# The stretch between two attentions goes by halves of the tokens, and the second half's query columns move into the first unit of scores

## What was changed

FFN product, x2, moments, root, norm, turn, projection, split and spread of attention 1's queries are done for half 1 and then for half 0, each half in 128-column tiles of its own. The norm becomes a subtraction on VectorE and, once the root is there, a scaling on ScalarE. The scores start when half 1's columns of tiles 0 and 1 are there. Half 0's spread runs on TensorE inside the first unit, where four matmuls of zeros stood, and its two column copies on ScalarE, before the split of w2 and the first exponential. The second unit waits for all columns (`qa_sb` at 5). The split of w1's third quarter moves earlier on ScalarE, and the fourth quarter's to just before the copies of xd. Some counts of zero matmuls change. Semaphore counts follow; they are left out below.

```diff
-WARM = {'load': 22, 'ctx': 4, 'main_k': 2, 'columns': 3, 'max': 4, 'divide': 3, 'on': 2, 'x1': 3, 'stats': 7, 'stats1': 3, 'root': 4, 'fp6': 3,
-        'xd': 3, 'x2': 4, 'turned': 3, 'main_q': 7, 'last': 8}
+WARM = {'load': 22, 'ctx': 4, 'main_k': 2, 'columns': 2, 'max': 4, 'divide': 3, 'on': 2, 'x1': 3, 'stats': 7, 'stats1': 5, 'root': 3, 'fp6': 3,
+        'xd': 2, 'x2': 2, 'turned': 3, 'main_q': 4, 'last': 8}
...
-        TURNED_BV, BIASES = bank(6), [bank(6, 0, 128), bank(2, S, 128)]
+        TURNED_BV, BIASES = bank(6), [bank(6, 0, 128), bank(4, S, 128)]
         TURN = {0: {1: bank(2, 0, 128), 0: bank(7, 0, 128)}, 1: {1: bank(7, 0, 128), 0: bank(1, 0, 128)}}
         Y = {0: {1: bank(0, 0, 128), 0: bank(1, 0, 128)}, 1: {1: bank(5, 0, 128), 0: bank(6, 0, 128)}}
-        FFN = (bank(2, 0, 128), bank(5, 0, 128))
+        FFN = (bank(3, 0, 128), bank(4, 0, 128))
+        TURNED_XD = (bank(2, 0, 128), bank(7, 0, 128))
+        TURNED_XN = (bank(3, 128, 128), bank(7, 0, 128))
+        MAIN_Q = (bank(7, S, 128), bank(2, 0, 128))
+        COLUMN_Q = {1: (bank(0), bank(6)), 0: (bank(5), bank(6, S))}
...
+            def query_rows(q):
+                for t in range(NT):
+                    pe.matmul(half(COLUMN_Q[q][t // 2], t % 2), place[:, 2], ones_r[:, 0:128], start=(q, t) in ((1, 0), (1, 2), (0, 0)),
+                              stop=False, skip_group_check=True)
+            def query_spread(part, rows_of, q, wait, stop):
+                pe.wait_ge(s[wait], 3 - q)
+                for t in range(NT):
+                    last = pe.matmul(half(COLUMN_Q[q][t // 2], t % 2), part[:, t], half(rows_of, q), start=False, stop=stop,
+                                     skip_group_check=True)
+                    if stop:
+                        last.then_inc(s["q_col"], 1)
+            def project_query(q):
+                pe.wait_ge(s["wnat_q1"], 1)
+                pe.wait_ge(s["normedT_sb"], 3 - q)
+                pe.matmul(MAIN_Q[q], wnat["q", 1][:], half(xnT[1], q), start=True, stop=True, skip_group_check=True).then_inc(s["q_ps"], 1)
+            def turn_query(q):
+                pe.wait_ge(s["normed_y"], 2 - q)
+                pe.transpose(TURNED_XN[q], xn["lny"][:, q], ident).then_inc(s["normedT_ps"], 1)
...
                     pe.wait_ge(s["qa_sb"], 2)
-                if n == 0:
-                    keep_warm("max", bank(6) if l == 0 else bank(5))
+                if (l, n) == (0, 0):
+                    keep_warm("max", bank(6))
+                if (l, n) == (1, 0):
+                    pe.wait_ge(s["lo_q"], 3)
+                    pe.wait_ge(s["qa_sb"], 3)
+                    query_spread(spread_hi["q"], hi["q"], 0, "hi_q", False)
+                    query_spread(spread_lo["q"], lo["q"], 0, "lo_q", True)
                 if (l, n) == (0, 0):
                     pe.wait_ge(s["bv_sb"], 2)
...
             keep_warm("fp6", MAIN)
-            stack_rows("q", 1, (0, 1))
+            pe.wait_ge(s["v1_sb"], 4)
+            query_rows(1)
             pe.wait_ge(s["chain_step"], QUANT_STEPS + 14)
-            keep_warm("fp6", MAIN)
-            pe.wait_ge(s["xd_sb"], 2)
-            turn(TURNED, lambda qt: xd[:, qt * NB:qt * NB + NB].rearrange("p n k -> p (n k)")).then_inc(s["xdT_ps"], 1)
+            keep_warm("fp6", bank(1))
+            for k, q in enumerate((1, 0)):
+                pe.wait_ge(s["xd_sb"], k + 1)
+                pe.transpose(TURNED_XD[q], xd[:, q * NB:q * NB + NB].rearrange("p n k -> p (n k)"), ident).then_inc(s["xdT_ps"], 1)
             pe.wait_ge(s["wdT_sb"], 1)
-            pe.wait_ge(s["v1_sb"], 4)
-            keep_warm("xd", bank(6))
-            pe.wait_ge(s["xdT_sb"], 1)
-            for qt in range(2):
-                pe.matmul(FFN[qt], half(xdT, qt), wdT[:], start=True, stop=True, skip_group_check=True).then_inc(s["ffn_ps"], 1)
-            keep_warm("x2", bank(6))
-            pe.wait_ge(s["x2_sb"], 2)
-            stack_rows("q", 1, (2, 3))
+            pe.wait_ge(s["ks_sb"], 3)
+            keep_warm("xd", bank(1))
+            for k, q in enumerate((1, 0)):
+                pe.wait_ge(s["xdT_sb"], k + 1)
+                pe.matmul(FFN[q], half(xdT, q), wdT[:], start=True, stop=True, skip_group_check=True).then_inc(s["ffn_ps"], 1)
+            query_rows(0)
+            keep_warm("x2", bank(1))
+            pe.wait_ge(s["x2_sb"], 1)
             pe.wait_ge(s["qo1_in"], 16)
             bias_of_output(1)
-            keep_warm("stats1", bank(5))
+            keep_warm("stats1", bank(1))
             pe.wait_ge(s["ln_rstd"], 3)
-            keep_warm("root", bank(5))
-            turn_normed("lny", TURNED)
-            keep_warm("turned", bank(5))
-            pe.wait_ge(s["qo1_in"], 16)
-            pe.wait_ge(s["normedT_sb"], 2)
-            project("q", 1, MAIN, xnT[1])
-            keep_warm("main_q", bank(5))
-            pe.wait_ge(s["hi_q"], 2)
-            spread_high("q", range(NT))
-            pe.wait_ge(s["lo_q"], 2)
-            spread_low("q", 1, range(NT))
-            keep_warm("columns", bank(2))
+            keep_warm("root", bank(1))
+            turn_query(1)
+            keep_warm("turned", bank(1))
+            project_query(1)
+            keep_warm("main_q", bank(1))
+            turn_query(0)
+            query_spread(spread_hi["q"], hi["q"], 1, "hi_q", False)
+            project_query(0)
+            query_spread(spread_lo["q"], lo["q"], 1, "lo_q", True)
+            keep_warm("columns", bank(1))
             first_columns(1)
             for m in range(2):
                 for j in range(2):
                     query_score(1, 0, j, m)
             pe.wait_ge(s["ks_sb"], 3)
...
-            def query_columns(l):
-                copy(qs[l][:, 0], COLUMN["q"][0], "q_col", 4 * l + 1, "qa_sb")
-                copy(qs[l][:, 2:4].rearrange("p t q -> p (t q)"), bank(6, 0, 512), "q_col", 4 * l + 4, "qa_sb")
+            def query_columns():
+                copy(qs[0][:, 0], COLUMN["q"][0], "q_col", 1, "qa_sb")
+                copy(qs[0][:, 2:4].rearrange("p t q -> p (t q)"), bank(6, 0, 512), "q_col", 4, "qa_sb")
+            def query_half(q, p):
+                copy(qs[1][:, 2 * p:2 * p + 2, q * 128:q * 128 + 128], COLUMN_Q[q][p].rearrange("p (t q) -> p t q", t=2),
+                     "q_col", 4 * (2 - q) + 2 * p + 2, "qa_sb")
+            def turned_query(q):
+                copy(half(xnT[1], q), TURNED_XN[q], "normedT_ps", 3 - q, "normedT_sb")
+            def high_query(q):
+                act.wait_ge(s["q_ps"], 3 - q)
+                act.activation(half(hi["q"], q), MAIN_Q[q], ACT.Identity, bias=bias("q", 1)).then_inc(s["hi_q"], 1)
+            def normed_query(q):
+                act.wait_ge(s["ln_rstd"], 4 - q)
+                act.wait_ge(s["centred_y"], 2 - q)
+                act.activation(xn["lny"][:, q], xn["lny"][:, q], ACT.Copy, scale=rstd["lny"][:, q:q + 1]).then_inc(s["normed_y"], 1)
             def exp_unit(l, n):
...
             high_part("k", 1, KMAIN[1])
             copy(wdT[:], bank(4, 0, 128), "wdT_ps", 1, "wdT_sb", scale=0.125)
+            split_high(w1h, w1raw, 2, "w1_in1", 16, "w1h_sb")
             act.wait_ge(s["left_k1"], 1)
...
             for p in range(2):
                 key_columns(1, p)
-            copy(xdT[:], TURNED, "xdT_ps", 1, "xdT_sb", scale=0.125)
-            for k in (2, 3):
-                split_high(w1h, w1raw, k, "w1_in1", 16, "w1h_sb")
+            split_high(w1h, w1raw, 3, "w1_in1", 16, "w1h_sb")
+            for k, q in enumerate((1, 0)):
+                copy(half(xdT, q), TURNED_XD[q], "xdT_ps", k + 1, "xdT_sb", scale=0.125)
             split_high(w2h, w2raw, 0, "w2_in", 16, "w2h_sb")
-            copy(xnT[1][:], TURNED, "normedT_ps", 2, "normedT_sb")
-            high_part("q", 1, MAIN)
-            query_columns(1)
+            normed_query(1)
+            turned_query(1)
+            normed_query(0)
+            high_query(1)
+            turned_query(0)
+            high_query(0)
+            query_half(1, 1)
+            for p in range(2):
+                query_half(0, p)
             split_high(w2h, w2raw, 1, "w2_in", 16, "w2h_sb")
...
-            def query_column(l):
-                dve.wait_ge(s["q_col"], 4 * l + 2)
-                dve.tensor_copy(qs[l][:, 1], COLUMN["q"][1]).then_inc(s["qd_sb"], 1)
+            def query_column():
+                dve.wait_ge(s["q_col"], 2)
+                dve.tensor_copy(qs[0][:, 1], COLUMN["q"][1]).then_inc(s["qd_sb"], 1)
+            def low_query(q):
+                dve.wait_ge(s["hi_q"], 3 - q)
+                dve.scalar_tensor_tensor(half(lo["q"], q), MAIN_Q[q], bias("q", 1), half(hi["q"], q).bitcast(F32),
+                                         ALU.add, ALU.subtract).then_inc(s["lo_q"], 1)
+            def query_rest(q):
+                dve.wait_ge(s["ffn_ps"], 2 - q)
+                dve.scalar_tensor_tensor(x2[:, q], FFN[q], groot[:, q:q + 1], x1[:, q], ALU.mult, ALU.add).then_inc(s["x2_sb"], 1)
```

(102 more changed lines are left out.)

## The program it belongs to

```python
x = x + tanh(g_xattn[0]) * attention0(layernorm(x), ctx)          # softmax with a block mask
x = x + tanh(g_ffn[0])   * ffn0(layernorm(x))                     # both operands rounded to fp6 blocks of 32
x = x + tanh(g_xattn[1]) * attention1(layernorm(x), ctx, side, mask)   # softmax, bias and padding by key
x = x + tanh(g_ffn[1])   * moe(x)                                 # 8 experts, top 2, then a layernorm
...
q = tgt @ Wq_w.T + Wq_b                                           # attention1
k, v = split(mem @ Wkv_w.T + Wkv_b)
scores = q @ k.T / sqrt(8) + attn_bias + pad
out = softmax(scores) @ v @ out_w.T + out_b
```

## The kernel as it stood

| | before |
|---|---|
| time, median of 3 (range) | 98.28 us (98.22 to 98.42) |
| the profiled execution | 98.55 us, of which the span of its slowest core is 96.8 us |
| spans of the 8 cores | 95.5 to 96.8 us |
| granted TensorE clock, mean of each core | 0.988 to 1.000 |
| busy share of the span: PE, DVE, ACT, POOL | 91%, 66%, 59%, 46% |

### Its profile

One profiled execution on the slowest core, in us unless ns is written; L12 is line 12 of the kernel. 1 busy time (PEld: TensorE's weight loads), 2 busy tenths in 40 slices (PEclk: granted clock), 3 DMA queues, 4 the chain that ended last, 5 costly groups with the idle time before them and its releaser, 6 DMA issues. The chain is left out here.

```text
span 96.8 us, 2384 instructions; the slowest of 8 cores (95.5 to 96.8 us)
## 1 busy us (share of the span) xinstructions
PE 87.9 (91%) x926; PEld 78.0 (81%) x926; DVE 63.5 (66%) x176; ACT 57.3 (59%) x133; POOL 45.0 (46%) x71
## 2 busy tenths in 40 slices
PE   5998999999999788999999998989999999999910
PEld 5985988888979666887879885869999999998910
DVE  5824348899469946339987504643899788798570
ACT  3333375796443949357899462228986998886000
POOL 4799899894100432069999990140000033300620
PEclk9999999999999999999999999999999999999995
DMA  1899999998100000000000000000000000000001
GB/s 23 197 212 302 290 314 328 326 332 308 54 0 10 3 0 0 0 0 0 0 7 0 7 0 0 0 0 0 7 0 0 0 0 0 7 3 0 0 0 54
DMA packets 2671, 6.74 MB, mean 70 GB/s; under 512 B 719, under 2 KB 1616, under 8 KB 2276
## 3 DMA queue, kind: packets, MB, share of 16 engines
q1 hardware_dynamic: 2308, 6.32, 21.9%
q10 hardware_dynamic: 288, 0.19, 0.8%
q0 software_dynamic: 64, 0.08, 0.3%
HBM read 6.46 MB, written 0.13 MB: 68 GB/s over the span
## 5 line engine op out<-in xcount | busy, mean ns | idle before, releaser
L272 PE MATMUL BK<-zeros 128*128 128x256 f32 x102 | 19.3, 327 | 2.4 <-DVE zeros L1001 1.2
L865 DVE TENSOR_REDUCE mxs<-BK 128x2 fp32r<-128x512 f32 (+1 forms) x28 | 17.6, 684 | 5.2 <-PE BK L332 2.9
L272 PEld LDWEIGHTS BK<-zeros 128*128 128x128 f32 x102 | 15.7, 220 | 3.1 <-DVE zeros L1001 1.2
L708 ACT ACTIVATE P<-BK 128x512 f32<-128x512 f32 (+1 forms) x28 | 14.2, 579 | 3.4 <-PE BK L378 3.3
L729 ACT ACTIVATE P<-BK,late 128x256 f32<-128x256 f32 x32 | 12.5, 478 | 1.7 <-PE BK L466 1.7
L988 DVE TENSOR_TENSOR stacks_sb<-P,stacks_sb 128x512 fp32r<-128x512 f32 x16 | 10.9, 691 | 1.6 <-ACT stacks_sb L735 1.2
L1111 POOL TENSOR_TENSOR w1l<-w1raw,w1h 128x1024 fp32r<-128x1024 f32 x4 | 9.4, 2374 | 3.4 <-DVE lo_q L851 3.4
L357 PE MATMUL BK<-stacks_sb 32*128 32x128 f32 (+1 forms) x112 | 9.5, 282 | 0.1
L482 PE MATMUL BK<-stacks_sb,w2h 128*128 128x256 f32 x32 | 9.5, 297 | 0.1
L1111 POOL TENSOR_TENSOR w2l<-w2raw,w2h 128x1024 fp32r<-128x1024 f32 x4 | 9.4, 2387 | 0.0
L462 PE MATMUL BK<-hi_k,w1h 128*128 128x256 f32 x32 | 9.2, 287 | 0.1
(11 more groups left out here) (221 smaller groups left out, 203.7 us busy)
## 6 DMA issues: line engine op xcount, KB each, us to landing
w1raw<-in_w SPq DMA_DIRECT2D x2, 1024.0 KB, 11.3
w2raw<-in_w SPq DMA_DIRECT2D x1, 2048.0 KB, 18.4
late<-in_late SPq DMA_DIRECT2D x1, 472.0 KB, 7.1
wkv<-in_kv SPq DMA_DIRECT2D x1, 320.0 KB, 9.6
wqo<-in_qo SPq DMA_DIRECT2D x1, 320.0 KB, 10.3
wkv<-in_kv SPq DMA_DIRECT2D x1, 256.0 KB, 5.5
wqo<-in_qo SPq DMA_DIRECT2D x1, 256.0 KB, 6.5
cin<-in_ctx ACTq DMA_DIRECT2D x1, 128.0 KB, 3.3
```

The costliest lines, as they stand in the source:

```text
L272: pe.matmul(dst, zeros[:, 0:128], zeros[:], start=start, stop=True, skip_group_check=True)
L708: act.activation(P[:, at:at + len(ts) * w], bank(kbank(2 * n + j), 0, len(ts) * w), ACT.Exp, scale=SCALE).then_inc(s["exp_sb"], 1)
L865: dve.tensor_reduce(mxs[l][:, q, at:at + len(ts)], BK[:, QBANKS[l][n][j]].rearrange("p (h k) -> p h k", k=keys), AX, ALU.max).then_inc(s[" ...
```

## Expected

A serial chain was taken to bind up to attention 1's first scores (1.85 us earlier), then ScalarE; the sixth exponential 0.6 us earlier leaves about 0.55 us of gain, hence 97.7 us, range 97.1 to 98.3.

## On the chip

Run time went down by 0.61%.

The changed kernel takes 97.63 us (median of 6 runs, 97.50 to 98.08) against 98.25 us before in the same comparison (98.1 to 98.5). The ratio is 0.9939, 95% interval 0.9915 to 0.9963: 0.6 us faster.

The account below looks back on a forecast made before the run.

Parts of the forecast that it names:

- The total: Whole kernel: predicted 97.7 us, range 97.1 to 98.3; chance 0.74 of faster by over 0.2%.
- a serial chain binds up to the first scores, and ScalarE from there: From FFN product to attention 1's first scores engines wait in turn; then ScalarE, idle only 0.43 us until the sixth exponential.
- Half 1's residual 0.7 us earlier: After the FFN product: one turn, one 128-column copy and one product suffice, residual at 35.6 instead of 36.32 us.
- First scores 1.85 us earlier: Attention 1's first scores at about 41.1 us instead of 42.97, through 128-column steps and a shorter norm.
- No earlier first exponential: ScalarE before attention 1's exponentials: copies from 42.7 (0.9 us), then split (1.05); first exponential near 44.7, hardly before 44.84.
- Sixth exponential 0.6 us earlier by running back to back: ScalarE in attention 1: exponentials without idle time put the sixth near 48.8 us, 0.6 us earlier than before.
- What follows keeps its pace: After the sixth exponential: weighing and mixture keep their pace, so the whole gains about 0.55 us.
- The other side: Half 0's copies 1.1 us later, exponentials from near 45.8, TensorE waits until 49.9, kernel 98.75 us; chance of slower 0.14.

## Afterwards

### Why the prediction was right, and where its steps missed

**The main cause.** The kernel is 0.6 us faster (ratio 0.9939) since attention 1's first scores start 1.35 us earlier and ScalarE therefore no longer waits 0.43 us between the first exponentials; no more than that arrives, because ScalarE does half 0's column copies and a split of w2 (the write of the high part of a quarter of that weight) before the first exponential. Four runs show it. With half 0's spread back ahead of the first scores, the halving kept and seven matmuls of zeros in TensorE's gaps, the first scores came 11.90 us after the keys' low part, as late as before the change (11.86), and the kernel took 98.24 us (ratio 0.9992): halving the chain without the late columns is worth nothing. With the split moved into ScalarE's idle time ahead of the copies it took 97.06 us (0.9856), though the first scores started no earlier; the same move in the kernel before brought nothing (1.0004). With one more ScalarE copy of 0.52 us ahead of the first exponential, and five matmuls of zeros to keep TensorE's clock, it took 98.18 us (0.9996), and the residual after attention 1 came 0.51 us later. Late columns without the halved chain, the moved splits of w1 and the new counts of zeros were not tried by themselves.

**The total.** I said 97.7 us, range 97.1 to 98.3; it is 97.63.

**That a serial chain binds up to the first scores, and ScalarE from there**: in the kernel before the chain bound further, up to the first exponentials. ScalarE waited 0.63 us for TensorE before the first and 0.43 us before the third, and moving the split away there changed no mark. In the changed kernel the chain binds up to half 0's columns (ScalarE is idle for 1.71 us before it can copy them); from there ScalarE does.

**Half 1's residual 0.7 us earlier**: it was 0.42 (4.80 against 5.22 us after the keys' low part). The first turn came 0.20 us earlier (34.15 - 30.68 against 34.77 - 31.10), since it needs the rounded values of one half only; the rounding to fp6 ahead of it is unchanged. The smaller turn and the smaller copy added 0.1 each. I mis-sized this term by 0.3.

**First scores 1.85 us earlier**: they were 1.35. Of the missing 0.5 us, 0.3 are those above. The rest lies between the residual and the first scores, where I gave one sum and priced no step: they lie 5.71 us apart (before 6.65), and I had 5.5. ScalarE's passes show how little a halved step saves. The high part took 0.37 us for 128 columns and 0.47 for 256, so half the columns took off 0.10 us; the new scaling by the root took 0.40, the plain copy 0.28. The Trainium skill, "ScalarE: Activation LUTs", section "What ACT_TABLE_LOAD costs", gives 186 ns and 0.833 ns for each element of a row, 93 ns more for each operand that is a pointer to one value for each partition. The traces agree: an estimate by these figures gives 293 ns for the plain half copy (measured 0.28 us) and 386 ns for a half pass with one such pointer (0.40 and 0.37 us).

**No earlier first exponential**: right, 13.78 against 13.72 us, but partly by luck, as errors cancelled. Half 0's copies began 12.29 us after the low part, where I had them at 11.6: 0.5 of the 0.7 us is the lateness of the first scores. But they held ScalarE for 0.54 us, not the 0.9 that I took from a row whose second copy had 512 columns, and the split held it for 0.95, not 1.05. Had the two taken my 1.95 us, the first exponential would have come 0.46 us later, and I estimate from the run with the extra copy, where 0.52 us in this place cost 0.5 at the end, that about 0.1 us of the gain would have been left.

**Sixth exponential 0.6 us earlier by running back to back**: right; TensorE's last wait came 0.55 us earlier, 0.43 of it the idle time that vanished. The first four exponentials take 2.06 us from end to end, before 2.65.

**What follows keeps its pace**: right; the residual after attention 1 is 0.55 us earlier as well.

**The other side**, the copies another 1.1 us late and 98.75 us, happened in part: the copies came 0.7 us later than my forecast, and shorter copies made up for most of it. Its size was fair: 0.52 us of extra work in that place cost 0.5 us.

**What the prediction did not see** is TensorE's clock: two small edits of the changed kernel lost it and cost 4 to 6 us. The last section has the numbers.

### What to carry to other kernels

When a serial chain is shortened, ask which engine takes over at its end and how full its list is from there; in this kernel a head start of 1.35 us was worth 0.6 us, little more than the 0.43 us of idle time that ScalarE lost. Work that no engine waits for yet (here a weight split of 1.06 us) belongs in the gap ahead of the critical instructions, and its place has to be looked at again after every change of the chain: the same move was worth 0.0 before the change and 0.8% after it. Halving a pass on ScalarE saves only its columns, not its fixed part: 0.47 us became 0.37.

### What the runs showed of the hardware that was not expected

Short stops of TensorE went with a clock that was halved for long. With half 0's spread moved ahead of the first scores, TensorE's matmuls stood still for 0.39 us, ran for 1.9 us and stood still for 0.39 us again, as its timeline on core 0 shows:

```profile
41.54 0.63 PE L307 MATMUL BK<-hi_q,w2l 128*128 128x128 f32 x4 [0.39 <-ACT stacks_sb L720]
...
43.84 1.28 PE L412 MATMUL BK<-neg,mxs 128*128 128x256 f32 x4 [0.39 <-DVE mxs L946]
```

The granted clock of core 0 then fell from 1.0 to 0.5 (from 2.4 to 1.2 GHz) at about 44.6 us and stayed there until about 58, though TensorE was busy without a break from 46 to 58 (4.00 of 4.00 us in three windows). Six of the eight cores fell in that execution, and it cost 5.7 us (103.99 against 98.24 with seven matmuls of zeros in the gaps). The Trainium skill, "TensorE: Matmul & The Clock Gate", section "What's actually happening", says that the clock is throttled by default and that activity releases the throttle. The trace agrees in that the clock fell after the two stops and came back after unbroken work, and that zeros in the gaps kept it.

The extra ScalarE copy did the same: TensorE stood still for 0.62 us for an exponential, and the kernel took 102.24 us in the profiled execution, against 98.18 us with five matmuls of zeros placed there. But the stops alone do not decide: cores 1 and 4, which kept their clock, had the same two stops of 0.39 to 0.40 us as core 0, and with the extra copy a core that kept it (core 0) had the same stop of 0.62 us as one that fell (core 1, 0.63 us). Core 1 in the run with the spread moved, which kept its clock:

```profile
41.00 0.63 PE L307 MATMUL BK<-hi_q,w2l 128*128 128x128 f32 x4 [0.40 <-ACT stacks_sb L720]
...
43.29 1.09 PE L412 MATMUL BK<-neg,mxs 128*128 128x256 f32 x4 [0.39 <-DVE mxs L946]
```

Core 0, which kept it, and core 1, which fell, in the run with the extra copy:

```profile
45.61 0.32 PE L391 MATMUL BK<-stacks_sb 32*128 32x128 f32 x1 [0.62 <-ACT P L766]
...
45.53 0.32 PE L391 MATMUL BK<-stacks_sb 32*128 32x128 f32 x1 [0.63 <-ACT P L766]
```

So a single clean execution does not show that an order keeps the clock. What decides between the cores, and why the changed kernel keeps the clock although it has two waits for exponentials near 45 us that the kernel before has not, is open.
